# Recommendation tower: field pairs in six full passes and a rest pass, small tables in six groups by size, tile 0's first passes in parts of 512 columns

## The edit

A half has six full passes of three distances, of which passes 2 and 3 also carry 11 rows of a distance more (128 rows in all), and a seventh pass, the rest: the other 28 rows of these two distances, 56 rows, for columns 0 to 511 in partitions 0 to 55 and for columns 512 to 1,023 in partitions 64 to 119. Its operations on VectorE and ScalarE are 512 columns wide, and its matmuls come in pairs, one in either group of partitions; both its factors are brought by eight transfers of 28 rows. The small tables are sorted by size (six of 10 blocks of 128 rows, thirteen of 8) and picked in six groups of at most four. In tile 0 the copy of `left`, the twists' completion and the products go in parts of 512 columns; the twists multiply 117 rows in place of 39, of which 78 have the weight zero. Folding the weights comes earlier in VectorE's order, PREPARE_AT is a tick later for tiles 1 and 3, and TensorE has more idle turns at the start.

```diff
-BLOCKS, BLOCK = 3, 7
-ROWS = BLOCKS * FIELDS
-LAST_ROWS = 2 * FIELDS
-ORDER = (6, 0, 1, 2, 3, 4, 5)
-PASSES = len(ORDER)
+BLOCKS, BLOCK = 3, 6
+RUN_ROWS = BLOCKS * FIELDS
+ROWS = 128
+EXTRA = ROWS - RUN_ROWS
+COPIES = ROWS + 8
+MORE = {2: BLOCKS * BLOCK, 3: BLOCKS * BLOCK + 1}
+FULL = BLOCK
+PASSES = FULL + 1
+REST_RUN = FIELDS - EXTRA
+REST_ROWS, REST_GROUP = len(MORE) * REST_RUN, 64
+REST_DMAS = 2 * len(MORE) * 2
 TWISTED = 2
 HALVES = 2
 HALF_B = TILE // HALVES
+PARTS = 2
...
+TABLE_BLOCKS = (10,) * 6 + (8,) * 13
+SMALL_TABLES = len(TABLE_BLOCKS)
+TABLE_GROUPS = ((0, 3, 10), (3, 3, 10), (6, 4, 8), (10, 4, 8), (14, 4, 8), (18, 1, 8))
...
-EARLY_GROUPS = 7
+EARLY_GROUPS = PICK_GROUPS
...
-IDLE_TURNS, LEFT_IDLE_TURNS = 6, 10
+FIRST_IDLE_TURNS, IDLE_TURNS, LEFT_IDLE_TURNS = 10, 13, 10
...
-PREPARE_AT = {1: 7, 2: 6, 3: 8}
+PREPARE_AT = {1: 8, 2: 6, 3: 9}
...
-    steps += wraps[:1] + sum(adds[:EARLY_ADDED], []) + [("idle", 0, 0, 0)] + wraps[1:] + sum(adds[EARLY_ADDED:], [])
+    steps += wraps[:1] + sum(adds[:EARLY_ADDED], []) + [("idle", 0, 0, 0)] + wraps[1:] + [("fold", 0, 0, 0)] + sum(adds[EARLY_ADDED:], [])
     steps += [("left", 0, g, 0) for g in range(2)] + [("idle", 0, 1, 0)] + [("keep", 0, g, 0) for g in range(2)]
-    return steps + [("fold", 0, 0, 0)] + [("twist", 0, i, 0) for i in range(TWISTED)] + [("highs", 0, 0, 0)]
+    return steps + [("twist", 0, i, 0) for i in range(TWISTED)] + [("highs", 0, 0, 0)]
...
+            if name == "chunks" and any(s[0] == "left" for s in fillers):
+                continue
...
-        twist_sb = sb("twist_sb", [FIELDS, TWISTED, ROWS])
+        tripled = sb("tripled", [TILE, DIM, COPIES])
+        twist_sb = sb("twist_sb", [RUN_ROWS, TWISTED, RUN_ROWS])
...
+        rest = [[sb(f"rest{i}_{side}", [ROWS, BANK]) for side in range(2)] for i in range(2)]
...
+            return slice(0, REST_GROUP + REST_ROWS if i == FULL else ROWS if i in MORE else RUN_ROWS)
+        def rest_rows(part):
+            return slice(part * REST_GROUP, part * REST_GROUP + REST_ROWS)
...
+        def left_part(t, g, s):
+            rows = slice(s * HALF_B, (s + 1) * HALF_B)
+            return wide_columns(left[t % 2][:, :], g)[:, rows, :], by_sample(wides[g][0:ROWS, :])[:, rows, :]
...
-                    for i in range(PASSES):
-                        n = ring_number(t, s, i)
-                        if n < 0:
+                    wait_left_half(sp, t, s)
+                    columns = left[t % 2][:, half(s)]
+                    for i in range(FULL):
+                        r = ring_number(t, s, i)
+                        if r < 0:
                             continue
-                        if n >= RING:
-                            sp.wait_ge(products_ready, n - RING + TWISTED + 1)
-                        for j in range(pass_blocks(i)):
-                            first = FIELDS - BLOCK * j - ORDER[i]
-                            sp.dma_start(right[n % RING][j * FIELDS:(j + 1) * FIELDS, :],
-                                         left[t % 2][first:first + FIELDS, half(s)]).then_inc(right_in[n % RING], 16)
+                        place = r % RING
+                        if r >= RING:
+                            sp.wait_ge(products_ready, products_done(number(t, s, i) - PASSES))
+                        for j in range(BLOCKS):
+                            first = FIELDS - BLOCK * j - i
+                            sp.dma_start(right[place][j * FIELDS:(j + 1) * FIELDS, :], columns[first:first + FIELDS, :]).then_inc(right_in[place], 16)
+                        if i in MORE:
+                            first = FIELDS - MORE[i]
+                            sp.dma_start(right[place][RUN_ROWS:ROWS, :], columns[first:first + EXTRA, :]).then_inc(right_in[place], 16)
+                    u = rest_number(t, s)
+                    sp.wait_ge(rest_cleared, 4)
+                    if u >= 2:
+                        sp.wait_ge(products_ready, products_done(number(t, s, FULL) - 2 * PASSES))
+                    for part in range(PARTS):
+                        for j, distance in enumerate(MORE.values()):
+                            rows = slice(part * REST_GROUP + j * REST_RUN, part * REST_GROUP + (j + 1) * REST_RUN)
+                            for side, first in enumerate((EXTRA, FIELDS + EXTRA - distance)):
+                                sp.dma_start(rest[u % 2][side][rows, :],
+                                             columns[first:first + REST_RUN, quad_columns(part)]).then_inc(rest_in[u % 2], 16)
...
+            for sides in rest:
+                for side in sides:
+                    nc.vector.memset(side[:, :], 0.0).then_inc(rest_cleared, 1)
...
-                    picked[i % PICKED][:, 0:n, :, :],
-                    pick_bank(i)[:, 0:n * SMALL_COLS].rearrange("b (f h d) -> b f h d", f=n, h=SMALL_BLOCKS),
-                    block_mask[:, g, :].unsqueeze(3).to_broadcast([TILE, n, SMALL_BLOCKS, DIM]), ALU.mult).then_inc(picks_out, 1)
+                    by_block(picked_flat[i % PICKED], i), by_block(pick_bank(i), i),
+                    block_mask[:, g, 0:h].unsqueeze(3).to_broadcast([TILE, n, h, DIM]), ALU.mult).then_inc(picks_out, 1)
...
+                to = prod[n % PRODS]
+                if i == FULL:
+                    u = rest_number(t, h)
+                    dve.wait_ge(rest_in[u % 2], 16 * REST_DMAS * (u // 2 + 1))
+                    nc.vector.tensor_tensor(to[rows, 0:BANK], rest[u % 2][0][rows, :], rest[u % 2][1][rows, :], ALU.mult).then_inc(products_ready, 1)
+                    return
...
+                if not whole(t):
+                    nc.vector.tensor_tensor(to[rows, :], left[t % 2][rows, half(h)], factor[rows, :], ALU.mult).then_inc(products_ready, 1)
+                    return
+                for part in range(PARTS):
+                    cols = quad_columns(part)
+                    if n < TWISTED:
+                        dve.wait_ge(twisted, PARTS * n + part + 1)
+                    nc.vector.tensor_tensor(to[rows, cols], left[t % 2][rows, quad_columns(HALVES * h + part)], factor[rows, cols],
+                                            ALU.mult).then_inc(products_ready, 1)
...
+                cols = slice(0, BANK if s[3] == FULL else WIDE)
+                nc.vector.tensor_tensor(prod_lo[n % LOS][rows, cols], prod[n % PRODS][rows, cols],
+                                        prod_hi[n % HIS][rows, cols].bitcast(F32), ALU.subtract).then_inc(lo_ready, 1)
...
+                if t == 0:
+                    nc.vector.tensor_copy(*left_part(t, g, 0)).then_inc(first_left[g], 1)
+                    nc.vector.tensor_copy(*left_part(t, g, 1)).then_inc(wide_out[g], 1)
+                else:
+                    nc.vector.tensor_copy(wide_columns(left[t % 2][:, :], g), by_sample(wides[g][0:ROWS, :])).then_inc(wide_out[g], 1)
...
+                wait_left_half(pe, 0, 0)
+                pe.wait_ge(wide_out[i], wide_fill[i]["left", 0, i, 0] + 1)
                 rows = pass_rows(i)
-                for part in range(2):
-                    cols = slice(part * BANK, (part + 1) * BANK)
-                    last = mm(wides[i][rows, cols], twist_sb[:, i, rows], left[0][0:FIELDS, cols], start=True, stop=True)
-                last.then_inc(twisted, 1)
+                for part in range(PARTS):
+                    cols = quad_columns(part)
+                    mm(wides[i][rows, cols], twist_sb[:, i, rows], left[0][0:RUN_ROWS, cols], start=True, stop=True).then_inc(twisted, 1)
...
-                cols = slice(part * 512, (part + 1) * 512)
-                hi, lo = prod_hi[n % HIS][rows, cols], prod_lo[n % LOS][rows, cols]
-                terms = [(pair_w, prod[n % PRODS][rows, cols])] if whole(t) else [(pair_hi, hi), (pair_lo, hi), (pair_hi, lo)]
-                for at, (weights, moving) in enumerate(terms):
-                    last = mm(sums[:, cols], weights[rows, k, :], moving, start=(i == 0 and at == 0),
-                              stop=(i == PASSES - 1 and at == len(terms) - 1))
-                last.then_inc(contracted, 1)
+                whole_terms, terms = [(pair_w, prod[n % PRODS])], [(pair_hi, prod_hi[n % HIS]), (pair_lo, prod_hi[n % HIS]), (pair_hi, prod_lo[n % LOS])]
+                used = whole_terms if whole(t) else terms
+                for at, (weights, moving) in enumerate(used):
+                    for p in range(PARTS) if i == FULL else (part,):
+                        from_rows, cols = (rest_rows(p), slice(0, BANK)) if i == FULL else (rows, quad_columns(p))
+                        last = mm(sums[:, quad_columns(p)], weights[from_rows, i, :], moving[from_rows, cols], start=(i == 0 and at == 0),
+                                  stop=(i == PASSES - 1 and at == len(used) - 1))
+                        if at == len(used) - 1:
+                            last.then_inc(contracted, 1)
...
+                if i == 1:
+                    pe.wait_ge(eye_in, 16)
+                    for at in range(FIRST_IDLE_TURNS):
```

(100 more changed lines are left out.)

99 lines of the change are left out of this document (49 added, 50 removed).

## What the kernel has to compute

```python
# batch 512, M0 = 39 fields, D = 16, 128 maps in both layers, all f32
e = jnp.stack([tbl_f[ids[:, f]] for f in range(39)], axis=1)     # 512 x 39 x 16; tables of 1000 to 125000 rows
res, Xi = [], e
for W in (W0, W1):                       # W0: 39*39 x 128, W1: 39*128 x 128
    z = jnp.einsum('bmd,bnd->bdmn', e, Xi).reshape(B, D, -1)
    Xi = jnp.einsum('bdp,po->bod', z, W)
    res.append(Xi)
z = jnp.sum(jnp.concatenate(res, axis=1), axis=-1)               # 512 x 256
h = jnp.concatenate([z, dense_ctx], axis=1)
h = jnp.maximum(h @ W_top1 + b_top1, 0.0)
h = jnp.maximum(h @ W_top2 + b_top2, 0.0)
y = h @ W_top3
```

## The kernel as it stood

| | |
|---|---|
| median of three runs | 246.39 us |
| the profiled execution's own time, its span | 243.9 us, 242.1 us |
| PE, matmuls | 222.9 us busy (92%) |
| DVE | 167.5 us (69%) |
| ACT | 120.8 us (50%) |
| POOL, the 99 gathers | 122.3 us (51%), 32.6 us between them |
| chain that ended last | POOL 50%, PE 31%, issue 13% |
| transfers right<-left | 155 of 156 KB on SyncE's queue |

### One profiled run, no edit

The page is one execution under the profiler, slowest core; times in us unless marked ns, Lnnn a source line. Parts: engine busy times, 40 slices in busy tenths (PEclk is TensorE's granted clock), DMA queues, the critical chain, the costliest instruction groups (busy, mean ns, idle before and its releaser), DMA issues.

```text
span 242.1 us, 4658 instructions
## 1 busy us (share of the span) xinstructions
PE 222.9 (92%) x1719; PEld 173.3 (72%) x1719; DVE 167.5 (69%) x196; ACT 120.8 (50%) x219; POOL 122.3 (51%) x103
## 2 busy tenths in 40 slices
PE   1698999999669898999999999979999999999996
PEld 0576874554436456798888779858978898877995
DVE  2189995785693699969676996399769958623101
ACT  0667533114411586944566683556487642564202
POOL 4777777878877777887778788400000000000000
PEclk9999996899997999999999999999999999999999
DMA  5999406666656666624666464004666660000000
GB/s 140 288 289 308 114 7 183 181 196 170 181 176 176 183 180 181 189 60 117 186 180 193 131 181 114 5 0 152 189 185 181 179 177 3 3 1 0 3 3 0
DMA packets 17712, 32.59 MB, mean 135 GB/s; under 512 B 5108, under 2 KB 9884, under 8 KB 17690
## 3 DMA queue, kind: packets, MB, share of 16 engines
q1 hardware_dynamic: 14522, 31.48, 44.0%
q0 software_dynamic: 3168, 0.82, 3.7%
HBM read 7.52 MB, written 0.00 MB: 31 GB/s over the span
## 4 chain that ended last, share of the span: by engine, by line
POOL 50%; PE 31%; issue 13%; DVE 2%; DMA 2%; POOLq 1%; ACT 0%; DVEq 0%
POOL emb L490 50%; PE sums L902 11%; PE top_bank L1020 8%; PE wides L1003 4%; PE turn_bank L912 1%; PE turn_bank L982 1%; DMA emb<-tbl,ids_sb 1%; DVE prod_lo L601 1%; PE top_bank L1030 1%; DMA ids_sb<-ids 1%; PE top_bank L1040 1%; PE turn_bank L932 1%; PE top_bank L1032 1%; PE top_bank L1031 1%; PE wides L966 1%
## 5 line engine op out<-in xcount | busy, mean ns | idle before, releaser
L490 POOL DMA_INDIRECT emb<-tbl,ids_sb x99 | 122.1, 1233 | 32.6 <-issue 29.9
L594 DVE TENSOR_TENSOR prod<-left,right 117x1024 f32<-117x1024 f32 (+1 forms) x54 | 65.7, 1217 | 9.1 <-PE sums L902 6.1
L601 DVE TENSOR_TENSOR prod_lo<-prod,prod_hi 117x1024 fp32r<-117x1024 f32 (+1 forms) x42 | 51.4, 1223 | 20.9 <-ACT prod_hi L704 20.3
L704 ACT CAST prod_hi<-prod 117x1024 fp32r<-117x1024 f32 (+1 forms) x42 | 44.5, 1059 | 4.0 <-DVE prod L594 2.6
L1020 PE MATMUL top_bank<-gram,w_sb 128*128 128x128 f32 x312 | 38.3, 278 | 0.0
L1020 PEld LDWEIGHTS top_bank<-gram,w_sb 128*128 128x128 f32 x312 | 36.2, 192 | 1.8 <-issue 1.4
L902 PE MATMUL sums<-prod_hi,pair_hi 117*128 117x512 f32 (+1 forms) x84 | 37.0, 441 | 0.2 <-ACT x L714 0.2
L902 PE MATMUL sums<-prod_hi,pair_lo 117*128 117x512 f32 (+1 forms) x84 | 33.2, 395 | 0.0
L902 PE MATMUL sums<-prod_lo,pair_hi 117*128 117x512 f32 (+1 forms) x84 | 33.2, 395 | 0.0
L741 ACT COPY gram<-wides 128x320 f32<-128x320 f32 x60 | 21.3, 440 | 18.2 <-PE wides L1003 18.0
L902 PE MATMUL sums<-prod,x 117*128 117x512 f32 (+1 forms) x56 | 30.1, 664 | 0.0
(11 more groups left out here) (107 smaller groups left out, 234.6 us busy)
## 6 DMA issues: line engine op xcount, KB each, us to landing
right<-left SPq DMA_DIRECT2D x155, 156.0 KB
emb<-tbl,ids_sb POOLq DMA_INDIRECT x99
gram<-small SPq DMA_DIRECT2D x6, 240.0 KB, 4.2
wt<-W_top SPq DMA_DIRECT2D x1, 768.0 KB
wt<-W_top SPq DMA_DIRECT2D x1, 512.0 KB
x<-W_pairs SPq DMA_DIRECT2D x1, 351.0 KB
x<-W_mirror SPq DMA_DIRECT2D x1, 351.0 KB
dense_sb<-dense_t SPq DMA_DIRECT2D x1, 256.0 KB
```

What stands on the lines that cost most here:

```text
L490: nc.gpsimd.indirect_dma_start(emb[t % 2][:, f, :], None, tables[f], bass.IndirectOffsetOnAxis(ap=ids_sb[:, t, f:f + 1], axis=0)).then_inc ...
L594: nc.vector.tensor_tensor(prod[n % PRODS][rows, :], left[t % 2][rows, half(h)], factor, ALU.mult).then_inc(products_ready, 1)
L601: nc.vector.tensor_tensor(prod_lo[n % LOS][rows, :], prod[n % PRODS][rows, :], prod_hi[n % HIS][rows, :].bitcast(F32), ALU.subtract).then_ ...
L704: copy(prod_hi[n % HIS][rows, :], prod[n % PRODS][rows, :]).then_inc(hi_ready, 1)
```

## On the chip

New time over old: 1.041, so slower.

The changed kernel took 256.22 us (median of four runs, 253.64 to 256.62), the kernel before 245.35 us beside it: a ratio of 1.041 (95% interval 1.030 to 1.052), slower by about 10.9 us. The profiled execution took 253.64 us, its span is 251.8 us, 9.7 us more than the 242.1 of before. Medians here are over all executions of a kernel, ratios over those within 1.5% of its fastest.

A forecast was written before the change was run, and what follows sets the result against it. TensorE and GpSimd's gathers were taken to bound the kernel; behind the last gather, 3.7 us for a tick and 2.1 us for three rests gave 5.8 us off 246.4, stated as 240.8 us, 8 times in 10 between 237.0 and 245.0.

The forecast's parts named there:

- the two limits: Whole kernel: TensorE, busy 92% of the span, and GpSimd's 99 gathers, which say when tiles 1 and 3 can be prepared.
- one tick of 3.7 us: Behind the last gather: with the later preparation of tile 3, the order counts one tick less, 3.7 us saved.
- three rest passes of 0.7 us: Behind the last gather: paired matmuls halve the seventh pass on TensorE, 0.7 us in each of three halves, 2.1 us.
- that condition: SyncE's queue: small transfers cost as much to issue as large ones, 0.92 us each, giving 25.8 us a half.
- The rival's number: SyncE's queue: 28 issues a half outlast TensorE's some 23 us, about 253 us; only slower by over 2% had a chance, 0.09.
- the second limit: Tiles 1 and 3: copies of their fields wait for a gather until 62.38 and 156.55 us, which the change leaves alone.
- the fixed floor: Tile 3's preparation: the last gather holds it until 156.55 us as before; TensorE arrives some 2 us early and waits.
- The pairs of matmuls: Rest pass on TensorE: both partition groups run at once, 0.7 us less in each of six halves; otherwise 242.6 us.
- the terms behind the gathers: After the last gather: one tick less, 3.7 us, and three shorter rest passes, 2.1 us, together 5.8 us.

## Review

### Why the prediction was wrong

The change made the kernel 4.1% slower, from 245.35 to 256.22 us; I had forecast 240.8 us, with 9% for slower by over 2%.

**The main cause is SyncE's queue.** One issue of an SBUF-to-SBUF transfer took it 744 ns for 39 rows of 4 KB, 737 ns for 11 rows and 757 ns for 28 rows of 2 KB. The rest pass halves the matmuls' time but is brought by eight transfers in place of two, and the 11 rows more of two passes take one each, so a half has 28 issues in place of 20. The queue then issued from 34.4 to 220.2 us with 4.3 us of waits in all, where before it had waited 34.8 us, and VectorE waited 50.2 us for its factors (2.9 before). With these 64 transfers left out and every operation of the engines kept (the rest pass then multiplies constants), the kernel took 241.82 us, 1.9% less than the kernel before. With 64 transfers of one row added to the kernel before, and nothing of the change, that one became 2.1% slower.

**The step that failed** is the choice of the bound. The forecast took TensorE and the gathers as the two limits and counted what is saved there behind the last gather: one tick of 3.7 us and three rest passes of 0.7 us. (That is 5.8 us off 246.4, which gives 240.6 and not 240.8 us.) SyncE's queue stood only as a rival: 0.92 us an issue, 28 a half, 25.8 us against TensorE's 23, so 253 us, if small transfers cost as much as large ones. They did: 737 and 757 ns against 744. The kernel before could not settle that condition, as all its 155 copies have 39 rows; its loads from HBM in the first 8 us took 0.35 to 0.51 us an issue, two of them here:

```profile
1.71 0.35 SPq L441 DMA_DIRECT2D eye_sb<-eye  x1
7.27 0.51 SPq L453 DMA_DIRECT2D x<-W_pairs  x1
```

What had no ground was to forecast as if the condition failed. A queue with 34.8 us of slack, 16.6 of them in one wait, cannot take 63 issues of 0.75 us more (47 us) without loss. In the 38.67 us of the 42 issues that the price came from it had waited only 4.5 us.

**The rival's number is near in part by luck.** It gave 253 us and 256.22 were measured. Its 0.92 us an issue was 8% high (0.85 us measured, 23.9 us for 28), since those 4.5 us of waits are in it, and 253 us do not follow from it: 218 issues of 0.92 us from 34.7 us on end at 235 us, and with the 31.6 us that the changed kernel needs behind the last issue that is 267 us.

**Where the queue hurts most.** Without the rest transfers the two halves of tile 0 took 17.5 and 21.3 us, the later ones 20.0 to 26.2 us, so a `right` is asked for most often there. With the rest transfers of tile 0 alone the kernel took 252.75 us, 10.9 of the 14.4 us that all 64 cost. Tile 1 began 6.7 us later than with none (83.31 against 76.64 us), and tile 3 was still 7.0 us late: the later tiles did not catch it up. All 64 put tile 3 back by another 6.3 us. After tile 0 that run's queue had slack again (20.8 us of waits for `left`), so its loss is not the queue's length alone; about half of it is TensorE at a lower granted clock, as said below.

**The number of issues, and their rows.** The kernel took 241.82 us with no rest transfers, 248.72 with 64 of one row (a single execution) and 256.22 with 64 of 28 rows: about 7 us for issuing them at all and about 7 for their rows, of which a part is again the queue (757 ns an issue against 589).

**The gathers were not the second limit in the changed kernel.** I let tile 3's preparation wait for the last gather, at 156.55 us as before. In the changed kernel the last of the 99 gathers starts at 138.0 us, with no edit to them, and in the run without rest transfers at 141.7 us; tile 3's second copy of fields began at 165.2 and 154.2 us there, well behind them. The gathers' end moved by 16 us between kernels that issue the same ones, so the fixed floor in the sum did not hold. Why it moves was not tried; each is one execution, so whether the kernel or the execution moves it is open. With the later preparation alone the kernel before was 0.5% faster (0.992 to 0.999), about 1 us and not the 3.7 us that the sum took for it; in the trace of its slowest execution the last gather started at 158.2 us, and VectorE stood still for 10.6 us before the second copy of tile 3's fields began at 160.6. There the gathers did bind.

**What was right.** The pairs of matmuls do overlap: 0.23 us from one pair to the next (204.48 to 204.71 us), the price of a single matmul. The Trainium skill, page "TensorEngine Tiling (Array Packing)", section "Theoretical Speedup", gives up to 2x for a contracted dimension of at most 64, and these rows agree. With the rest pass's transfers left out the kernel took 241.8 us, near the forecast of 240.8. That is no proof of the forecast's account: such a kernel leaves out work, and the terms behind the gathers did not hold.

**The granted clock** was 0.959 on average in the changed kernel against 0.979. Its three dips lie behind stretches in which TensorE stood still for a part of the time: two neighbouring stretches of the changed kernel (bounds and length, busy us of PE, PEld, DVE, ACT and POOL, then the clock):

```profile
82.00:88.00 6.00, 3.00 (x17) 1.39 (x16) 3.88 (x6) 3.27 (x5) 4.48 (x6) 1.00 0.62 165
88.00:95.00 7.00, 7.00 (x48) 5.34 (x47) 5.92 (x6) 3.88 (x7) 5.78 (x5) 0.50 0.63 163
```

TensorE was busy for 3.00 of 6.00 us while `right` was late, and then had seven us of work at 0.50, the level of 1.2 GHz of the two (1.2 and 2.4); before, the clock was 1.00 from 80 to 100 us. Such a stall is not the only thing that a dip follows: the kernel before had one from 37.8 us on, behind 7.80 us of which TensorE was busy for 7.40. With no rest transfers the mean was 0.993, and with most of the 11-row transfers gone too, 1.00. The passes by themselves therefore do not lower it.

What it costs shows in TensorE's busy time for the same 1764 matmuls, without the rest transfers (span 240.0 us):

```profile
PE 218.6 (91%) x1764; PEld 171.6 (71%) x1764; DVE 159.7 (67%) x205; ACT 117.5 (49%) x213; POOL 110.3 (46%) x103
```

In the changed kernel they took 224.1 us, so of the 11.8 us between the spans TensorE was busy for 5.5 more and stood still for 6.3 more. With tile 0's rest transfers alone it was busy for 224.0 of 250.8 us, 5.4 us more, which is half of that run's 10.8 us over the run with none; tile 0 alone has 5.2 us of it. So late transfers cost twice, once as a stall and once as a lower clock behind it. In the changed kernel the queue hardly ever waited for TensorE or VectorE (4.3 us in all), so a full clock alone would have let its last issue end little earlier; that was not tried.

**What stays open.** With the rest transfers issued by ScalarE the kernel took 249.94 us (1.026), still 8 us over the run without them. The Trainium skill, page "DMA: Bandwidth & Descriptors", section "Issuing engines are not separate DMA queues", says that transfers begun on several engines share the same 16 transfer engines and that the move saves only the sequencer's time, usually small beside the transfer. The first half fits: with the move made VectorE still waited 22.5 us for `right`, against 14.8 with no rest transfers, and SyncE's own 154 issues took 139.2 us against 126.6. The second does not hold here, where 0.75 us of issue for each of 218 transfers was the limit. How much of the remaining 8 us is ScalarE's 49 us of issuing and how much the shared engines, no run tells apart. Putting the preparations a tick earlier there gave 1.010 in place of 1.026, but three of its six executions took 250 to 252 us, so that the order matters once the queue is not the limit is likely and not shown.

### What to carry to other kernels

A DMA-issuing queue is an engine: before splitting a transfer, multiply the number of issues by the time of one, and compare with the slack that its own waits show, stage by stage. A pass that is cheaper on TensorE may need more and smaller transfers, and here size bought little back (44 to 156 KB cost the same, and one row of 2 KB still 589 ns), so tile shapes ought to be chosen for few issues first. A short stall can cost more than its own length when the granted clock falls behind it. A pace that one execution shows for an engine off the diff, like the end of the gathers, need not hold in another kernel and is not a floor.

### What was not expected of the hardware

- One issue on SyncE's or ScalarE's queue of an SBUF-to-SBUF transfer: 737 to 768 ns at the median for 44 to 156 KB, and still 589 ns for one row of 2 KB.
- A granted clock of 0.50 behind a stretch in which TensorE was busy for half of the time, and 5.5 us more of TensorE's time for the same matmuls over the kernel.
- The last of the same 99 gathers started at 154.1 us in the kernel before and at 138.0 us in the changed one.

```profile
154.14 0.95 POOL L490 DMA_INDIRECT emb<-tbl,ids_sb  x1 [0.30 <-issue]
```

```profile
138.02 0.94 POOL L567 DMA_INDIRECT emb<-tbl,ids_sb  x1 [0.30 <-issue]
```

The first row is of the timeline of before, the second of the timeline after: the usual pitch of 1.25 us from one gather to the next is the same, but the mean of one fell from 1233 to 1070 ns, as 11 of them took over 1.4 us in place of 20, and the longest 1.96 us in place of 5.97.
